# Domain bias summed once and one window later, short-row transfers four windows apart, the orthogonal factor's small products in the first five groups

## The diff under test

The two bias tables are added once by VectorE (`dsum`), so that `bias_rows` has four products in place of eight, and it moves from window 6 to 7. The write of the domain matrices moves from window 12 of SyncE's list to 9; the four reads in short rows move from windows 16, 17, 18 and 19 to 13, 17, 21 and 25. The five small products and their copies leave the windows and go into the turns t = -1 to 3 of the group loop.

```diff
+        dsum = sb("dsum", [E2, A])
...
-                if w == 12:
+                if w == 9:
                     sp.wait_ge(s["dG_done"], 16)
                     ld(sp, dw_dram, dG[:, :], "dwd_done")
-                if w == 16:
+                if w == 13:
                     sp.wait_ge(s["dwd_done"], 16)
-                if 16 <= w < 16 + Q:
-                    q = w - 16
+                if w in (13, 17, 21, 25):
+                    q = (w - 13) // 4
                     ld(sp, dW[A * q:A * q + A, :, :],
                        dw_dram.rearrange("(h q) (a o) -> q a h o", q=Q, a=A)[q], "dW_done")
...
                     to_order(w - 4)
-                if POST + 1 < w <= POST + 6:
-                    copies(w - POST - 1)
...
                     spread(t)
+                if t <= 3:
+                    copies(t + 2)
                 if 0 <= t - 4 < NQ:
                     gate_tanh(t - 4)
...
-                if t == -1:
-                    copies(5)
...
+            dve.tensor_tensor(dsum[:, :], dbt, det, ALU.add)
             dve.tensor_tensor(db4s[:, :], db4, bk[6][:, 440:441], ALU.subtract).then_inc(s["of_pos_done"], 1)
...
-                    mm(bk[7][0:B // Q, cols], oh2r[:, q:B:Q], dbt, start=True, stop=False)
-                    last = mm(bk[7][0:B // Q, cols], oh2r[:, q:B:Q], det, start=False, stop=True)
+                    last = mm(bk[7][0:B // Q, cols], oh2r[:, q:B:Q], dsum[:, :], start=True, stop=True)
                 last.then_inc(s["bias_mm"], 1)
...
-                if w == 6:
+                if w == 7:
                     bias_rows()
-                if POST < w <= POST + 5:
-                    post(w - POST)
...
                 if t >= 0:
                     expert(t)
+                if t <= 3:
+                    post(t + 2)
                 if t + 1 < NQ:
                     down(t + 1)
```

## The program it belongs to

```python
# L1: per batch row an expert of 8:  y = layernorm(gelu(x @ Wi[e] + bi) @ Wo[e] + bo + x)
# L2: per batch row a domain of 16 (A = 32):
hidden = gelu(x @ down_W.T + down_b)
hidden = hidden @ expert_W[idx].T + expert_b[idx] + domain_emb[idx]   # the domain bias: two rows added
x = layernorm(hidden @ up_W.T + up_b + x)
# L3: gram_schmidt over the 32 columns of U and V
basis = gram_schmidt(U) @ gram_schmidt(V).T
response = ((x @ basis) @ basis.T[:, :32]) @ resp_w.T + resp_b + safety_bias
return x + strength * response        # strength: a small gate on the mean of x
```

## Where the time went without the edit

| what | before |
|---|---|
| median time of the runs | 165.42 us (164.46 to 165.44) |
| profiled execution, its own time | 166.79 us |
| its span in the trace | 164.9 us |
| TensorE matmul, busy | 146.2 us (89%) |
| VectorE, busy | 112.5 us (68%) |
| ScalarE, busy | 106.5 us (65%) |
| GpSimd, busy | 98.0 us (59%) |
| moved by DMA | 28.24 MB; 6441 of 18299 packets under 512 B |

### One profiled run, no edit

The page is one execution under the profiler, slowest core; times in us unless marked ns, Lnnn a source line. Parts: engine busy times, 40 slices in busy tenths (PEclk is TensorE's granted clock), DMA queues, the critical chain, the costliest instruction groups (busy, mean ns, idle before and its releaser), DMA issues. The chain is left out here.

```text
span 164.9 us, 4726 instructions
## 1 busy us (share of the span) xinstructions
PE 146.2 (89%) x1447; PEld 133.4 (81%) x1447; DVE 112.5 (68%) x532; ACT 106.5 (65%) x333; POOL 98.0 (59%) x199
## 2 busy tenths in 40 slices
PE   6899999989999959899999998999889889984970
PEld 2589999889998958799999997986667777874960
DVE  0776588878887876669878887433357878667730
ACT  3052685936879765587887866475689998856310
POOL 5152368886879785677887773213256655778342
PEclk9955799999999999999999999999999999998576
DMA  4568598996998999858787777200000001011222
GB/s 89 220 171 302 175 325 269 312 318 195 276 330 262 245 227 289 280 178 292 256 278 249 232 247 230 70 0 0 4 0 4 4 4 64 13 57 64 107 100 114
DMA packets 18299, 28.24 MB, mean 171 GB/s; under 512 B 6441, under 2 KB 6882, under 8 KB 18274
## 3 DMA queue, kind: packets, MB, share of 16 engines
q1 hardware_dynamic: 16220, 22.16, 43.1%
q0 software_dynamic: 1584, 5.24, 9.9%
q10 hardware_dynamic: 470, 0.53, 1.1%
HBM read 25.02 MB, written 2.65 MB: 168 GB/s over the span
## 5 line engine op out<-in xcount | busy, mean ns | idle before, releaser
L868 PE MATMUL bank<-xT,wi 128*128 128x128 f32 x304 | 41.8, 281 | 3.1 <-DMA wi<-in_l_w 3.1
L423 ACT ACTIVATE hT<-bank,vecW 128x128 f32<-128x128 f32 x152 | 43.0, 372 | 2.0 <-PE bank L868 2.0
L882 PE MATMUL bank<-wo,hT 128*128 128x128 f32 x304 | 42.2, 282 | 0.0
L868 PEld LDWEIGHTS bank<-xT,wi 128*128 128x128 f32 x304 | 37.6, 195 | 4.4 <-DMA wi<-in_l_w 4.1
L882 PEld LDWEIGHTS bank<-wo,hT 128*128 128x128 f32 x304 | 36.9, 192 | 0.4
L280 POOL TENSOR_TENSOR gsv<-Zp,phalf 64x1 f32<-64x1 f32 x32 | 22.8, 713 | 20.7 <-DVE Zp L637 20.5
L408 ACT ACTIVATE x1T<-bank,vecW 128x128 f32 x38 | 17.4, 458 | 26.2 <-PE bank L890 26.2
L292 POOL TENSOR_TENSOR rstd<-ve,mhalf 128x1 f32<-128x1 f32 x38 | 20.9, 551 | 3.2
L606 DVE SCALAR_TENSOR_TENSOR xr<-xg,tr,xr 128x128 f32<-128x128 f32 x40 | 16.6, 428 | 3.4 <-ACT xr L369 3.4
L633 DVE BATCH_NORM_STATS2 bst<-bank 128x6 f32<-128x128 f32 x38 | 10.9, 288 | 9.4 <-PE bank L882 9.3
L652 DVE TENSOR_SCALAR y<-bank,mv,rstd 128x128 f32<-128x128 f32 x38 | 15.2, 399 | 0.6 <-POOL rstd L292 0.6
(11 more groups left out here) (212 smaller groups left out, 279.1 us busy)
## 6 DMA issues: line engine op xcount, KB each, us to landing
wi<-in_l_w SPq DMA_DIRECT2D x38, 256.0 KB, 4.0
wo<-in_l_w SPq DMA_DIRECT2D x38, 256.0 KB, 3.6
prm<-in_params SPq DMA_DIRECT2D x1, 852.5 KB, 5.7
dw_by_batch<-dG SPq DMA_DIRECT2D x1, 512.0 KB, 4.7
dW<-dw_by_batch SPq DMA_DIRECT2D x4, 128.0 KB, 6.8
eobd<-zeros SPq DMA_DIRECT2D x1, 256.0 KB, 3.7
cst<-in_const_f ACTq DMA_DIRECT2D x1, 193.5 KB, 5.7
cst<-in_const_f ACTq DMA_DIRECT2D x1, 182.0 KB, 2.6
```

Of the source, the lines that this page charges most:

```text
L423: act.activation(hT[:, w % 2, c * NP:(c + 1) * NP], half(w, c), ACT.Gelu, bias=vecW[:, c, w:w + 1]).then_inc(s["gelu_done"], 1)
L868: last = mm(half(w, c), wi[:, w % NWI, c * D:(c + 1) * D], xT[:, w, :], start=True, stop=True)
L882: last = mm(OT[w % 3][:, 0:NP], hT[:, w % 2, c * NP:(c + 1) * NP], wo[:, w % NWI, c * D:(c + 1) * D], start=False, stop=(c == IC - 1))
```

## Measured

The kernel now needs 2.9% less time.

Over the runs the changed kernel takes 160.24 us (median; 160.02 to 160.64) against 165.43 us before: a ratio of 0.971, with a 95% interval of 0.966 to 0.976. Timed once more in a later series, the same two kernels took 160.93 and 163.95 us, a ratio of 0.980 (0.974 to 0.986). The change is faster in both; how much differs, and part of this study is why. A time is the median of all runs of a kernel, while a ratio compares the means of those runs that lie within 1.5% of the fastest of their kernel, so that a ratio is not always the quotient of the two times beside it.

A forecast was written before the change was run, and what follows sets the result against it. TensorE bounds the window stage, except DMA at the short rows; ScalarE is tightest in the groups' steady turns. Terms -1.2 - 2.5 - 3.2 + 1.3 = -5.6 us gave 159.8; forecast 160.2 us, range 158.2 to 162.6.

The forecast's parts named there:

- The products: Window stage: one small product costs its window 0.65 us; moving five out was to take 3.2 us off.
- give back 1.3 us in the groups: Group stage: eight copies, up to 2 us of ScalarE, partly in idle time; with TensorE's products, 1.3 us put back.
- The bias: Gap of 1.7 us between windows: half eight small products, rest mostly waiting for ScalarE's copy; 1.2 us off.
- The short rows: Window stage: 3.1 us of TensorE idle; reads four windows apart should each hide in free DMA; 2.5 us off.
- The slower side: SyncE's in-order list: early write waits for gathered matrices, holding weights several windows; about 168 us; chance of slower 0.02.
- 0.4 us of allowance: Whole kernel: 160.2 us said against a sum of 159.8, since a faster stage meets its DMA sooner.

## Review

### Why the prediction was right in its time and wrong in its shares

The main cause of the measured gain is the move of the five small products out of the last windows. With that move alone the kernel took 0.976 (0.970 to 0.982) of the time before, on a chip where the whole change took 0.980; with everything but that move it took 0.997 (0.988 to 1.006), on another chip. As the unchanged kernel differed from itself by 1.4% in one series, the times alone would be thin evidence; the traces carry it. In all ten traces the end of the window stage, from window 34 to the first expert product, took 14.91 or 14.92 us with the products in it and 11.37 or 11.38 without. TensorE is the pace-setter there: it was busy 13.82 of 14.91 us and is busy 11.05 of 11.37, so each product, and what the engine waited and refilled around it, lengthened the stage. Of the 3.54 us, 2.77 us are busy time and 0.77 us idle time of TensorE, and 0.69 us of the latter are one wait, of the first product for ScalarE's copy. First the kernel before, then the changed one, where the second product (line 901) runs between the expert products and the next down product of the groups:

```profile
102.38 0.21 PE L898 MATMUL bank<-cst,Zs 64*32 64x64 f32 x1 [0.69 <-ACT xT L375]
...
104.83 0.40 PE L901 MATMUL bank<-prm,tt_s 32*32 32x128 f32 x2
```

```profile
105.44 0.23 PE L898 MATMUL bank<-cst,Zs 64*32 64x64 f32 x1
...
106.78 0.45 PE L995 MATMUL bank<-hid,dW 32*32 32x32 f32 x32
107.05 0.38 PE L901 MATMUL bank<-prm,tt_s 32*32 32x128 f32 x2
...
107.75 0.42 PE L976 MATMUL bank<-x1T,prm 128*32 128x128 f32 x8
```

In the groups TensorE had 27.53 - 24.34 = 3.2 us of idle time and ScalarE 3.9 us; the products and copies add 1.29 and 0.74 us of busy time there, and the groups grow by 0.30 us only. The products are the same; what was saved is the place where they stand.

Step by step:

- The products cost 3.2 us in the windows, it was said. They cost 3.54 us. Right in mechanism, 10% small; one gap of 0.65 us, times five, did for an estimate because the windows with one product grew by 0.7 to 1.0 us and the last two products together cost 0.9 us.
- They would give back 1.3 us in the groups. They gave back 0.30 us. This is a term that missed. It counted the eight copies against ScalarE as if most of them lay in its way, though the prediction itself had seen that the engine's idle time lies in the first turns, which is just where the copies went; in the trace of before, 2.4 of the engine's 4.3 us of idle time from 113 to 143 us lie in the first 9 us.
- The bias was to give 1.2 us, some of it perhaps turning into waits for weights. Windows 6 to 8 took 7.11 us and then 5.90, so 1.2 us it was in the first pair of traces; in the second trace of before they took 6.76 us, 0.9 us more than after. Both parts that the prediction named are there: in the kernel before, TensorE waits 0.69 us for ScalarE's copy and then has 1.04 us until the next window; in the changed kernel it does not wait and the four products take 0.60 us.

  ```profile
  33.70 0.27 PE L941 MATMUL bank<-prm,oh2r 18*32 18x32 f32 x2 [0.69 <-ACT xT L375]
  ```

  In windows 6 to 13 little is left of it: 18.11 and 17.77 us before, 17.73 and 17.51 us after, but 17.00 us with the new bias and the old place of the short rows. So 0.6 us went back, to the early write: with the write and the reads three windows later it is 16.99 us.
- The short rows were to give 2.5 us. This is the step that failed. The 3.1 us of idle TensorE that it went by are a matter of the execution, and the one traced took 166.79 us, 1.4 us over the median (the second trace of that kernel too is of a long one, 166.36 us): with the four reads in a row, windows 13 to 23 took 26.88, 25.40, 26.90 and 23.63 us in four traces. Four windows apart they took 22.9 to 23.8 us in six, but one or two of the four reads then lie outside that stretch. Over windows 8 to 34, which hold all four in every kernel, it is 58.8 to 62.2 us in a row and 58.4 to 59.7 us apart: the spacing gains between nothing and 3.8 us there, and the stage varies less; 0.6 us is paid for the early write. Nor do the terms simply add up. With the reads in a row and the new bias, TensorE came to window 13 at 47.12 us, 0.8 us earlier than in the first trace of before, and took the longest of all for windows 13 to 23; that what is gained ahead of the reads is lost at them is an inference from four traces. In the times the move does not show: with only the write and the reads moved, the kernel took 0.996 (0.989 to 1.004) of the time before, and with only these put back, the changed kernel took 0.973 (0.962 to 0.984).
- The slower side was to be SyncE's list, held up by the early write. It happened in small: in the first trace of the change SyncE waited 1.4 us for the gathered matrices, and window 10 then 0.45 us for its weights; not for several windows. In the second trace window 10 waited 0.36 us without any wait of SyncE for the gather, so the write ahead of the weights remains as the likely cause; no run moved the write alone. With the write and the reads three windows later both waits were gone, windows 6 to 13 were 0.7 us shorter and windows 23 to 34 were 0.8 us longer.

The forecast was 160.2 us, a sum of 159.8 and 0.4 us of allowance, and 160.24 us was measured. That it was met so closely is luck: 1.0 us too much was given back, and the term for the short rows was true of the trace that it was read from, but not of others. The fall of 5.2 us belongs to that comparison; in a later series it was 3.0 us (163.95 to 160.93), about the 3.54 - 0.30 us of the small products alone. Between the first two traces the stretches do add up to all of it and more: 3.54 us at the end of the windows, 3.41 in windows 13 to 23, 0.38 in windows 6 to 13, less 0.30 in the groups and 0.2 elsewhere, together 6.8 us of span.

Where the rest went shows at the start of group 7. The kernel before came there at 141.41 and 141.15 us, the changed kernel at 134.43 and 135.59, the kernel with only the small products moved at 136.34. The last stretch then took 23.67 and 23.81 us in the changed kernel, with a mean clock of 0.79, and 21.46 us in the other, with 0.87. So in these traces what the changed kernel was ahead by is given up again at a lower clock; whether the change brings that fall about, or chance does, is not shown.

The Trainium skill, DMA: Bandwidth & Descriptors, section "Why small descriptors are slow (HBM only)", says that each packet carries a fixed overhead and each DMA operation a fixed 32 bytes of descriptor metadata, which weighs most in small ones. The traces point the same way: in a row, a read of 128 KB in rows of 128 bytes took 6.8 us to land (median of four), a weight block of 256 KB for `wi` 4.0 us; four windows apart it was 4.9 us against 4.2. The time to land holds the waiting behind other transfers too, so how much of it is that overhead no run here shows.

What stays open: why the same instructions moved 286 GB/s in one execution and 256 in another with a DMA share of 1.01 and 0.94; and how much of the rows' gain in the window stage reaches the end, since where TensorE's clock falls later moves the end by 2 us either way. The products' own time and the waits around them in the windows are apart in the trace only; no run tried them apart, nor the sum of the two tables apart from the later window of the bias.

### What to carry to other kernels

Small dependent work beside a long loop is best put where the pace-setter has idle time, and that is read by stretch: 3.5 us in windows where TensorE was busy 13.82 of 14.91 us became 0.3 us in groups where it had 3.2 us to spare. A wait for DMA that is read from one trace is one draw; before it goes into a sum at full size, look at a second execution of the same kernel. And where a transfer moves up in an in-order list, look whether what it waits for moves up too.

### What the runs showed of the hardware that was not expected

TensorE's clock falls to its lower level, 1.2 GHz in place of 2.4, at places that differ from execution to execution. After the first expert product of group 7, the last group, all kernels run nearly the same list, and yet that stretch took 23.35 to 23.81 us in five traces and 21.17 to 21.55 us in the other five, with a mean clock of 0.78 or 0.79 in the former and 0.87 or 0.93 in the latter. The last but one of the response products shows it, first in the changed kernel, then in the one with the short-row reads put back in a row (start, duration):

```profile
149.47 1.91 PE L1043 MATMUL bank<-M,x2T 128*128 128x128 f32 x8
```

```profile
151.11 1.05 PE L1043 MATMUL bank<-M,x2T 128*128 128x128 f32 x8
```

In both, the engine had stood idle for 1.7 us some microseconds earlier, waiting for VectorE's sum, so that alone does not tell them apart. The changed kernel and the kernel before had the fall in both of their traces. The same thing cost the kernels with the old bias in two of five traces: after the wait at the bias and its eight products, window 7 ran at a mean clock of 0.56 and took 3.85 us in place of 2.2, and windows 6 to 13 took 19.4 us in place of 17.8 to 18.1. With the new bias none of five traces shows it; five are too few to call it cured.

The Trainium skill, TensorE: Matmul & The Clock Gate, says in "What's actually happening" that the array's clock is gated by how busy the engine has been, and that the number of products which run at half rate changes from run to run of one kernel. The traces agree: two traces of the changed kernel differ in the first 20 us, where the first shows a mean clock of 0.50 from 8 to 16 us and the second 1.00.
